# Layer-norm scaling moved from VectorE to ScalarE, and the tail's variance constant folded into its sum

**Profile.** The page is one execution under the profiler, slowest core; times in us unless marked ns, Lnnn a source line. Parts: engine busy times, 40 slices in busy tenths (PEclk is TensorE's granted clock), DMA queues, the critical chain, the costliest instruction groups (busy, mean ns, idle before and its releaser), DMA issues.

```text
span 1253.1 us, 30462 instructions
## 1 busy us (share of the span) xinstructions
PE 1115.6 (89%) x9492; PEld 644.7 (51%) x9584; DVE 970.0 (77%) x2173; ACT 636.3 (51%) x1330; POOL 594.5 (47%) x475
## 2 busy tenths in 40 slices
PE   4789899999999999999999999999999999998823
PEld 2446464555656455555655455565545555554412
DVE  3577767787878888887888878787888888777476
ACT  1245554645555555545555564555556555554411
POOL 2012352636464564547455463646456454747321
PEclk8789999999999999999999999999999999999956
DMA  3342333333413333241423323241333322130000
GB/s 108 96 125 73 107 81 95 83 104 80 119 49 97 93 82 95 79 115 46 131 66 87 102 67 107 77 120 50 96 93 83 95 80 74 53 101 7 19 17 17
DMA packets 81894, 102.37 MB, mean 82 GB/s; under 512 B 11700, under 2 KB 61364, under 8 KB 81844
## 3 DMA queue, kind: packets, MB, share of 16 engines
q1 hardware_dynamic: 81844, 101.72, 29.1%
HBM read 63.41 MB, written 23.07 MB: 69 GB/s over the span
## 4 chain that ended last, share of the span: by engine, by line
PE 63%; DVE 20%; issue 8%; ACT 2%; DVEq 1%; POOL 1%; POOLq 0%; ACTq 0%
PE O L708 10%; PE MX L678 9%; PE ST L693 8%; PE SH L744 6%; PE SH L715 4%; PE SH L789 4%; PE MX L682 3%; PE SH L761 3%; PE SH L756 3%; PE SH L736 3%; DVE mx L1027 2%; PE ST L696 2%; DVE xn L1045 2%; PE SH L778 2%; DVE zr L1145 2%
## 5 line engine op out<-in xcount | busy, mean ns | idle before, releaser
L1027 DVE TENSOR_REDUCE mx<-MX 128x1 f32<-128x384 f32 (+3 forms) x704 | 430.9, 637 | 113.5 <-PE MX L682 99.1
L886 ACT ACTIVATE PT<-ST 128x512 f32<-128x512 f32 (+1 forms) x704 | 361.3, 558 | 135.5 <-PE ST L696 131.9
L558 POOL TENSOR_TENSOR psum<-PT 128x768 f32<-128x768 f32 x128 | 229.8, 1816 | 178.6 <-ACT PT L886 172.3
L678 PE MATMUL MX<-KT,QT 96*128 96x512 f16 (+3 forms) x1024 | 255.8, 303 | 19.8 <-DVE mx L1027 15.9
L693 PE MATMUL ST<-QT,KT 98*128 98x512 f16 (+1 forms) x704 | 236.4, 364 | 4.3 <-ACT PT L886 2.0
L708 PE MATMUL O<-PT,V 128*32 128x512 f32 (+3 forms) x2048 | 181.8, 444 | 16.4 <-ACT PT L886 16.0
L678 PEld LDWEIGHTS MX<-KT,QT 96*128 96x128 f16 x1024 | 91.6, 98 | 158.8 <-issue 65.1
L682 PE MATMUL MX<-maskneg,identb 128*128 128x128 bf16 (+2 forms) x676 | 162.1, 240 | 0.0
L618 POOL TENSOR_TENSOR trs<-tve,mhalf 128x16 f32<-128x16 f32 x30 | 87.3, 2912 | 146.2 <-DVE tve L1183 144.9
L696 PE MATMUL ST<-masknegT,identb 128*128 128x128 bf16 (+1 forms) x640 | 147.8, 231 | 0.0
L618 POOL TENSOR_TENSOR rs<-ve,mhalf 128x4 f32<-128x4 f32 x32 | 32.6, 1018 | 195.3 <-DVE ve L1040 195.3
(11 more groups left out here) (179 smaller groups left out, 1701.0 us busy)
## 6 DMA issues: line engine op xcount, KB each, us to landing
QT<-q_scratch SPq DMA_DIRECT2D x128, 256.0 KB, 3.8
adj_i<-adj SPq DMA_DIRECT2D x16, 1024.0 KB, 6.4
q_scratch<-qhi SPq DMA_DIRECT2D x64, 128.0 KB
q_scratch<-qlo SPq DMA_DIRECT2D x64, 128.0 KB
mrep<-nonzero_scratch SPq DMA_DIRECT2D x64, 128.0 KB
xin<-x SPq DMA_DIRECT2D x16, 256.0 KB, 3.0
x2ring<-x SPq DMA_DIRECT2D x16, 256.0 KB, 2.5
KT<-khi SPq DMA_DIRECT2D x128, 32.0 KB, 3.1
```

The costliest lines, as they stand in the source:

```text
L558: pool.tensor_tensor(psum[:, e0:e0 + ne], first, second, ALU.add).then_inc(added, 1)
L678: nc.tensor.matmul(MX[:, mx_bank(n, pos), i * w:i * w + w], QT[0:96, n, e0 + i, P * c:P * c + P], KT[0:96, n, 0:w], start=(i == 0), stop=F ...
L886: nc.scalar.activation(PT[:, n % 2, a:a + ne * w], ST[:, (11 * n + c) % 2, 0:ne * w], ACT.Exp, scale=SCALE).then_inc(exp_done, 1)
L1027: nc.vector.tensor_reduce(mx[:, n % 2, e0:e0 + ne, c], tile, AX.X, ALU.max).then_inc(mx_free, 1)
```

**Old kernel.**

| | before |
|---|---|
| time, median of 3 | 1255.77 us |
| time of the profiled execution | 1255.02 us |
| its span | 1253.1 us |
| mean granted TensorE clock | 0.962 |
| TensorE busy | 1115.6 us (89%) |
| VectorE busy | 970.0 us (77%) |
| ScalarE busy | 636.3 us (51%) |
| GpSimd busy | 594.5 us (47%) |
| chain of waits, by engine | PE 63%, DVE 20%, issue 8%, ACT 2% |

**Task.**

```python
def _layernorm(x, axis=-1, eps=1e-05):
    m = jnp.mean(x, axis=axis, keepdims=True)
    v = jnp.var(x, axis=axis, keepdims=True)
    return (x - m) / jnp.sqrt(v + eps)
...
# GNN layer
a = adj.astype(x.dtype)
h = jnp.einsum('bnf,fu->bnu', x, W_msg)
msg_sum = jnp.einsum('bij,biu->bju', a, h)
...
out = jnp.einsum('bnf,fu->bnu', x, W_upd) + messages + bias
return jax.nn.relu(out)
...
# attention and FFN layer: D = 32, EPS = 1e-08
scores = jnp.einsum('bnesd,bntd->bnest', q, k) * d ** 0.5 + causal
att = jax.nn.softmax(scores, axis=-1)
...
hn = layernorm(mixed + resid, ln_g, ln_b)
...
hx = layernorm(hx + fx, fnorm_g, fnorm_b)
...
x = x + _L0_gnn_ref(_layernorm(x, axis=-1), adj, ...)
x = x + _L0_ffn_ref(_layernorm(x, axis=-1), ...)
```

**Patch.** The wide norms: VectorE computes only the 128x4 tile `shift` = -mean * rs, in one instruction, and ScalarE then computes xn = rs * x + shift in four 128x128 instructions, at the same position (0, 3) or (1, 11) of its own order. TensorE waits for ScalarE in place of VectorE. The tail's norms: ScalarE squares xc / sqrt(32), each group of 32 squares has a 33rd column that holds the constant 1e-8, and one sum over 33 gives variance plus constant; VectorE's separate scale-and-add (`tve`) goes. The squares move out of the shared spare space into a tile of their own.

```diff
 SCALAR_AT = {
-    "adj": (0, 4), "lex": (2, 14), "sq": (0, 11), "sq2": (2, 4), "fex": (3, 11),
+    "xn": (0, 3), "xn2": (1, 11), "adj": (0, 4), "lex": (2, 14), "sq": (0, 11), "sq2": (2, 4), "fex": (3, 11),
 }
...
+        self.sqe = squares.rearrange("p (g d) -> p g d", d=D + 1)
+        self.sq = self.sqe[:, :, 0:D]
...
+            pool.memset(squares[:].rearrange("p a (g d) -> p (a g) d", d=D + 1)[:, :, D:D + 1], EPS_FFN)
...
                     elif name == "xnT":
-                        pe.wait_ge(g_dve.sem, g_dve.after(v + 1, "xn"))
+                        pe.wait_ge(g_act.sem, g_act.after(v + 1, "xn"))
...
+                def normalise(b, src, two):
+                    act.wait_ge(g_dve.sem, g_dve.after(b, "shift" + two))
+                    for c in range(C):
+                        i = nc.scalar.activation(xn[:, c, :], src[:, c, :], ACT.Identity, bias=shift[:, c:c + 1],
+                                                 scale=rs[:, c:c + 1])
+                    i.then_inc(g_act.sem, 1)
...
                                 act.wait_ge(t.dve.sem, t.dve.after(b, "xc"))
-                                nc.scalar.activation(t.sq, t.xc, ACT.Square).then_inc(t.act.sem, 1)
+                                nc.scalar.activation(t.sq, t.xc, ACT.Square, scale=float(D) ** -0.5).then_inc(t.act.sem, 1)
...
-                def normalise(b, src, two):
+                def mean_shift(b, two):
                     dve.wait_ge(g_pool.sem, g_pool.after(b, "rs" + two))
-                    for c in range(C):
-                        i = nc.vector.tensor_scalar(xn[:, c, :], src[:, c, :], mv[:, c, 0:1], rs[:, c:c + 1],
-                                                    ALU.subtract, ALU.mult)
-                    i.then_inc(g_dve.sem, 1)
+                    nc.vector.scalar_tensor_tensor(out=shift[:], in0=mv[:, :, 0], scalar=-1.0, in1=rs[:], op0=ALU.mult,
+                                                   op1=ALU.mult).then_inc(g_dve.sem, 1)
...
                     def variance(two):
                         dve.wait_ge(t.act.sem, t.act.after(b, "sq" + two))
-                        step("vs" + two, nc.vector.tensor_reduce(t.vs, t.sq, AX.X, ALU.add))
-                        step("ve" + two, nc.vector.tensor_scalar(t.ve, t.vs, 1.0 / D, EPS_FFN, ALU.mult, ALU.add))
+                        step("vs" + two, nc.vector.tensor_reduce(t.vs, t.sqe, AX.X, ALU.add))
```

More of the change, by code:

```diff
@@ L193, with __init__ @@
 class Tail:
-    def __init__(self, first, sem, tile):
+    def __init__(self, first, sem, tile, squares):
         self.first = first
+        self.sqe = squares.rearrange("p (g d) -> p g d", d=D + 1)
+        self.sq = self.sqe[:, :, 0:D]
         def groups(name):
@@ L203, in small @@
             return tile(f"{name}_{first}", NH * C)
-        self.y, self.xc, self.sq, self.xs = groups("ty"), groups("txc"), groups("tsq"), groups("txs")
+        self.y, self.xc, self.xs = groups("ty"), groups("txc"), groups("txs")
         self.fx, self.fo, self.mul = groups("fx"), groups("fo"), groups("fmul")
         self.g, self.w, self.u = self.y, self.sq, self.xs
-        self.sum, self.mean, self.vs, self.ve, self.rs = small("tsum"), small("tmean"), small("tvs"), small("tve"), small("trs")
+        self.sum, self.mean, self.vs, self.rs = small("tsum"), small("tmean"), small("tvs"), small("trs")
         self.fxT, self.nzf, self.h1r, self.h1m, self.out = [
@@ L213, in __init__ @@
         self.fmax, self.fsum, self.frec = [tile(f"{name}_{first}", C) for name in ("fmax", "fsum", "frec")]
-        self.dve = Steps(sem(f"tail_vector_{first}"), ("y", "sum", "mean", "xc", "vs", "ve", "xs", "nzf", "u", "w", "y2", "sum2",
-                                                       "mean2", "xc2", "vs2", "ve2", "xs2", "fmax", "fsub", "fsum", "frec", "fgs",
+        self.dve = Steps(sem(f"tail_vector_{first}"), ("y", "sum", "mean", "xc", "vs", "xs", "nzf", "u", "w", "y2", "sum2",
+                                                       "mean2", "xc2", "vs2", "xs2", "fmax", "fsub", "fsum", "frec", "fgs",
                                                        "out"), first)
@@ L301, in build @@
         rs = sb("rs", [P, C])
+        shift = sb("shift", [P, C])
         xn = sb("xn", [P, C, H])
@@ L351, in build @@
         mixed = sb("mixed", [P, C, NH, D])
-        tail_a = Tail(0, sem, lambda name, width: sb(name, [P, width])[:])
+        squares = sb("squares", [P, 2, NH * C * (D + 1)])
+        tail_a = Tail(0, sem, lambda name, width: sb(name, [P, width])[:], squares[:, 0])
         spare = PT[:].rearrange("p a w -> p (a w)")
@@ L360, in from_spare @@
             return spare[:, taken[0] - width:taken[0]]
-        tail_b = Tail(B - 1, sem, from_spare)
+        tail_b = Tail(B - 1, sem, from_spare, squares[:, 1])
         MX = ctx.enter_context(nc.psum_tensor("MX", [P, MX_BANKS, 512], F32))
@@ L403, in build @@
         khi_done = sem("k_high")
-        g_dve = Steps(sem("prep_vector"), ("stats", "aggr", "var", "xn", "deg0", "rec0", "gs0", "agg0", "deg1", "rec1",
-                                           "gs1", "agg1", "x2", "stats2", "aggr2", "var2", "xn2", "nz"))
-        g_act = Steps(sem("prep_scalar"), ("adj", "h0", "h1"))
+        g_dve = Steps(sem("prep_vector"), ("stats", "aggr", "var", "shift", "deg0", "rec0", "gs0", "agg0", "deg1", "rec1",
+                                           "gs1", "agg1", "x2", "stats2", "aggr2", "var2", "shift2", "nz"))
+        g_act = Steps(sem("prep_scalar"), ("xn", "adj", "h0", "h1", "xn2"))
         g_pool = Steps(sem("prep_pool"), ("rs", "rs2"))
@@ L639, in tail @@
                 if at == POOL_AT["trs"]:
-                    pool.wait_ge(t.dve.sem, t.dve.after(b, "ve"))
-                    power(t.pool, t.rs, t.ve)
+                    pool.wait_ge(t.dve.sem, t.dve.after(b, "vs"))
+                    power(t.pool, t.rs, t.vs)
                 if at == POOL_AT["trs2"]:
-                    pool.wait_ge(t.dve.sem, t.dve.after(b, "ve2"))
-                    power(t.pool, t.rs, t.ve)
+                    pool.wait_ge(t.dve.sem, t.dve.after(b, "vs2"))
+                    power(t.pool, t.rs, t.vs)
                 for step in ("g", "fx", "h1m", "g2", "fo", "fmul"):
@@ L792, in shared_use @@
                     elif name == "xn2T":
-                        pe.wait_ge(g_dve.sem, g_dve.after(v + 1, "xn2"))
+                        pe.wait_ge(g_act.sem, g_act.after(v + 1, "xn2"))
                         dst, full = shared(name, k)
@@ L963, in body @@
                         at = (k, s)
+                        if ph.prep and at == SCALAR_AT["xn"]:
+                            normalise(v + 1, xin, "")
+                        if ph.prep and at == SCALAR_AT["xn2"]:
+                            normalise(v + 1, x2, "2")
                         if ph.prep and at == SCALAR_AT["adj"]:
@@ L1070, in prep @@
                     if at == VECTOR_AT["xn"]:
-                        normalise(b, xin, "")
+                        mean_shift(b, "")
                     for i in range(2):
@@ L1093, in prep @@
                     if at == VECTOR_AT["xn2"]:
-                        normalise(b, x2, "2")
+                        mean_shift(b, "2")
                     if at == VECTOR_AT["nz"]:
```

**Predicted.** TensorE was taken to bound the steady state, busy 68.36 of 72.00 us a round. From 1255.8 us, minus 14 for shorter waits behind VectorE, plus 6 for ScalarE at the first norm, came about 1248 us, range 1234 to 1262.

**Effect.** The edit cost 4.8% of the run time.

The changed kernel took 1315.37 us (median of 4 runs, 1315.03 to 1316.02); the kernel before took 1255.32 us beside it. The ratio is 1.0482, with a 95% interval of 1.0464 to 1.0500: slower by 60 us, where 8 us faster was forecast.

What follows compares the result with a forecast made beforehand.

Steps and rivals of the forecast that it cites:

- ScalarE's new work: First norm: about 1.9 us with waiting against 1.07 idle; some 0.8 delays `Lsb`; charged 0.4 us a round, 6 us.
- beside the path: Steady state: most of what VectorE saves lies there; VectorE matters only where its backlog makes TensorE wait.
- the strongest case for slower: First norm: ScalarE, held for `shift`, delays exponentials, `Lsb`, xn by 1.9 us; about 1268 us; slower by over 0.3%: 0.20.
- start and end: Start and end of the run, where the chain is serial: a change of about 1 us.
- the second norm's 3.70 us on VectorE: Second norm: four VectorE instructions run 3.70 us, stretched by GpSimd's additions; TensorE then idles 0.62 us.
- the 0.62 us that TensorE stood behind VectorE's maxima: After the second norm: this TensorE wait should go, since ScalarE has idle time there.
- some 1.3 us idle there: Second norm: ScalarE's idle time, given as the reason why TensorE's wait behind the maxima should go.
- The small waits behind `mlo`: Each round: the shorter VectorE queue takes 0.2 to 0.4 us out of small waits behind `mlo` and the maxima.
- the 14 us forecast: Gain from the second norm's wait and small waits: about 0.9 us a round over some 15 rounds.
- lose 90 us of busy time and gain 5: VectorE: 54.2 + 17.8 + 18.4 us taken off; 32 `shift` instructions at an estimated 170 ns put back.

**Why the prediction was wrong.**

The prediction was 1248 us, within 1234 to 1262: TensorE sets the time, a shorter VectorE queue wins it 14 us, and ScalarE's new work costs 6. Measured were 1315.4 us against 1255.3. Some names used here: `mx` are the score maxima and `mlo` the low half of them, which VectorE computes and TensorE waits for; `Om` is the attention output times the mask; `Lsb` is ScalarE's copy of the exponentials' sums.

**The main cause is the place of VectorE's loop in its program.** The change removes 24 instructions ahead of the loop, which then begins at instruction 438 in place of 462. Its 284 instructions now touch four pieces of 128 instructions in place of three. At each of ten jumps back VectorE stands for 3.2 us (mean) at the first instructions and for 1.5 us more ahead of the norm statistics that follow, waiting for nothing that the profile names, and the instruction queue q14 carries 71 packets in place of 21. TensorE waits for `mlo` for 39.1 us in all where it had waited 12.1, and after standing for 3.8 us it runs at a granted clock of 0.54 for 6 us, mostly the lower level of 1.2 GHz. With 24 semaphore increments ahead of the loop, and the loop itself untouched, the changed kernel took 1270.1 us: 45 of the 60 us. The kernel before, with 104 increments ahead of its loop and nothing else, took 1312.3 us (one run) beside 1254.6; 50 of these 58 us lie in the ten rounds that begin with a jump back. The Trainium skill, in "Runtime: NRT & Kernel Launch", section "Instruction fetch mechanics", says that a taken branch to code outside the sequencer's present window has to wait for that code to be fetched by DMA; the trace agrees, with 5 more packets and 4.7 us of standstill at each jump back. The page has blocks of 16 KiB, 256 instructions, two of them. Here q14 moved 0.58 MB in 71 packets, some 8 KB each, which at the page's size of an instruction is 128. The moved loop of the kernel before stood still as well, though with blocks of 256 and a border where the changed kernel's second standstill puts one it would touch only two; the measurement decides.

**The step that failed** is the sum itself: it counted the durations of instructions and waits between engines, and held that instructions taken off VectorE can only help or lie beside the path. No term stood for where the remaining code lies, and that was worth 45 us. The range had no room for it, and neither had the strongest case for slower, 1268 us. With the loop in its old place the kernel comes near that case, at 1270.1 us, but partly by luck: in that case ScalarE holds up exponentials, `Lsb` and xn by 1.9 us a round and TensorE stands for all of it beyond what is won, while measured it waits 0.6 us a round for `Lsb` and xn, and 7 us more are lost in the first four rounds, where 1 us was allowed for start and end.

**The second cause is ScalarE at the first norm**, which the prediction had named and undersized. It charged 6 us. With the loop in its old place, both norms on ScalarE took 1270.1 us, and with the first back on VectorE the kernel took 1251.96 us: 18 us, or 20 by the ratios to the kernel before. Some 12 of these lie in the 11 rounds from the fifth on (72.3 against 71.2 us) and some 6 in the first four. The four scalings take 1.65 us, where 1.2 were estimated, since one takes 482 ns and not the 0.3 us of the plain 128x128 copy. In a round of the steady state they push `Lsb` and xn so far back that TensorE waits 0.35 and 0.29 us for them, 0.6 of the 1.1 us; the rest stands in no wait that the trace names. In the first round with both norms on ScalarE it starts xn at 8.57 us, when the weights have come, and TensorE's first transposes of it start at 10.34 us where they started at 8.90 us in the kernel before. The adjacency cast comes behind xn. The prediction allowed 1 us for start and end; with both norms on ScalarE and the loop in its old place, the first four rounds took 239.7 us against 232.4.

**Right, but given back:** the second norm's 3.70 us on VectorE and the 0.62 us that TensorE stood behind VectorE's maxima do go. With the loop in its old place that wait sums to 4.8 us over the run, where it was 15.9. But a new one takes its place. The timelines of GpSimd, VectorE, ScalarE and TensorE in that kernel (start, us, instruction, [idle before it]):

```profile
633.62 3.58 POOL L563 TENSOR_TENSOR psum<-PT 128x768 f32<-128x768 f32 x2 [0.67 <-ACT PT L892]
...
634.10 1.35 DVE L1061 SCALAR_TENSOR_TENSOR shift<-mv,rs 128x4 f32<-128x4 f32 x1
...
635.49 1.65 ACT L958 ACTIVATE xn<-x,shift,rs 128x128 f32<-128x128 f32 x4 [1.41 <-DVE shift L1061]
637.04 1.05 ACT L892 ACTIVATE PT<-ST 128x512 f32<-128x512 f32 x2
...
637.67 0.39 PE L699 MATMUL ST<-QT,KT 98*128 98x512 f16 x1 [0.77 <-ACT PT L892]
```

`shift` takes 1.35 us beside GpSimd's additions, ScalarE stands for 1.41 us until it is there, the exponentials come after the scalings, and TensorE stands for 0.77 us: more than the 0.62 won. Its waits for exponentials at the score products sum to 14.8 us over the run, where they were 2.0. The prediction had said that ScalarE has some 1.3 us idle there; that idle time was used up by the wait for `shift` before the scaling began. The small waits behind `mlo`, of which the shorter queue was to take 0.2 to 0.4 us a round together with those behind the maxima, did not shrink: they sum to 12.3 us, where they were 12.1. Of the 14 us forecast, 4 came, and only with the first norm back on VectorE (1251.96 us beside 1256.04).

**Mis-sized:** VectorE was to lose 90 us of busy time and gain 5. It went from 970.0 to 917.9 us, 52 less. `shift` took 21.8 us in all, mean 682 ns against the estimated 170, and the tail's `nzf`, which moved under GpSimd's additions, went from a mean of 516 to 811 ns. These two make some 21 of the 33 us by which the saving fell short; the rest is not assigned.

**Not settled:** with the first norm on VectorE and the rest as changed, a round is 0.4 us shorter than before, although the waits of TensorE that the trace names add up to nearly the same (29.1 us before and 28.9 us over the ten rounds). No run separates the tail's part from the second norm's. Why three pieces stay and four do not was not shown either, only that it is so in all eight kernels; that the pieces are of 128 rather than 256 instructions rests on the packets' size and on one run.

**What to carry to other kernels.**

Where an engine's program has a loop, an edit anywhere ahead of the loop can cost more than all that it was meant to win: compare the packets of the instruction queues before and after, and look for "issue" idle time at the first instructions of each turn. If it is there, pad the program ahead of the loop with a few cheap instructions and measure again before judging the edit itself. Work moved to a less busy engine still takes its place in that engine's order, together with the wait for its input; price that wait and what stands right behind it, not the engine's share of busy time.

**What the runs showed of the hardware.**

- VectorE's instructions came in packets of some 8 KB (0.58 MB in 71; the 50 packets added by the moved loop carried 0.41 MB). A loop that touched three pieces of 128 instructions ran with 21 packets in the whole run, one that touched four with 71 to 73, five for each jump back, and with 4.7 to 5.6 us of standstill each. Moving the loop from instruction 444 to 452 changed the time from 1332.0 to 1273.0 us.
- Two standstills at each of ten jumps back cost 45 us when the second one stood behind `mlo`, and 62 us when it stood six instructions earlier, before `Om`. They summed to 4.7 and 5.6 us a jump, which is 9 of the 17 us between them; that the place makes up the rest is read from TensorE's waits for `mlo` (39.1 and 64.0 us) and not shown by a run of its own.
- A 128x4 instruction with two SBUF inputs took 0.15 us alone and 1.35 us when started while the first of two 128x768 additions of GpSimd ran (from 633.62 us, 1.8 us each): it ended at 635.45, as that addition did. The Trainium skill, in "SBUF — State Buffer", section "SBUF: two separate sides", says that such an instruction of VectorE and one of GpSimd that reads SBUF hold a shared pair of ports one after the other, each for its whole length; the trace agrees.
- A scaling on ScalarE with scale and bias from SBUF took 482 ns for 128x128, where the plain copy of this size took 306 ns.
